# Ternary MLP: a quarter of the first product between two halves of the transposes, and a first tile that takes its weights piece by piece

**Profile.** How to read it: one execution, slowest core, us unless ns; L and a number is a source line. 1 busy time by engine, 2 the same in 40 slices (tenths; PEclk the granted TensorE clock), 3 DMA queues, 4 the chain that set the end, 5 groups by cost and what they waited for, 6 DMA issues and landing times. The chain is left out here.

```text
span 2491.1 us, 39313 instructions
## 1 busy us (share of the span) xinstructions
PE 2191.6 (88%) x12122; PEld 1821.0 (73%) x12123; DVE 1416.3 (57%) x3144; ACT 1038.7 (42%) x2327; POOL 403.6 (16%) x488
## 2 busy tenths in 40 slices
PE   5787787489998769999999999999699799999997
PEld 4565665367776657888888888888478578788785
DVE  4645636577775556778787777787542432422421
ACT  3755738144443444444444444444421322422421
POOL 0100101243441220000000000000116022322321
PEclk9999989789999889999999999999899899999998
DMA  6130312300000101011000110000412343533432
GB/s 181 39 87 18 90 43 56 135 1 0 0 0 1 40 13 43 22 35 30 18 25 24 32 30 17 26 26 5 156 35 36 122 122 59 136 75 59 105 56 40
DMA packets 60555, 126.97 MB, mean 51 GB/s; under 512 B 16144, under 2 KB 18704, under 8 KB 56864
## 3 DMA queue, kind: packets, MB, share of 16 engines
q1 hardware_dynamic: 46816, 97.41, 13.4%
q0 software_dynamic: 13632, 28.37, 6.3%
HBM read 79.04 MB, written 22.65 MB: 41 GB/s over the span
## 5 line engine op out<-in xcount | busy, mean ns | idle before, releaser
L2483 PE MATMUL e_psum<-e_w_hi,e_xt_hi 128*128 (+1 forms) x464 | 187.8, 405 | 13.1 <-DVE e_w_lo L2372 7.2
L2483 PE MATMUL e_psum<-e_w_hi,e_xt_lo 128*128 (+1 forms) x464 | 182.9, 394 | 0.0
L2483 PE MATMUL e_psum<-e_w_lo,e_xt_hi 128*128 (+1 forms) x464 | 182.7, 394 | 0.0
L1509 ACT ACTIVATE d_probs<-d_probs,d_low 128x128 f32<-128x128 f32 (+3 forms) x256 | 142.3, 557 | 76.3 <-DVE d_low L1597 76.2
L1626 DVE SCALAR_TENSOR_TENSOR x_res<-d_psum,d_rinv,x_res 128x512 f32<-128x512 f32 x256 | 172.8, 739 | 1.1 <-PE d_psum L1644 1.1
L364 DVE CUSTOM_DVE_ANT_0 a_masked<-a_psum,a_mask 128x256 f32<-128x256 f32 (+3 forms) x256 | 114.9, 487 | 102.5 <-PE a_psum L476 95.2
L488 PE MATMUL a_psum<-ident,a_probs 128*128 128x128 f32 x640 | 94.9, 303 | 64.4 <-DVE a_probs_t L379 37.5
L309 ACT ACTIVATE a_probs<-a_masked,a_low 128x256 f32<-128x256 f32 (+3 forms) x256 | 140.5, 561 | 8.7 <-DVE a_low L364 8.7
L2461 DVE TENSOR_TENSOR e_product<-e_gated,e_psum 128x512 f32<-128x512 f32 x54 | 37.1, 687 | 186.6 <-PE e_psum L2483 186.6
L488 PEld LDWEIGHTS a_psum<-ident,a_probs 128*128 128x128 f32 x640 | 81.2, 156 | 77.1 <-ACT a_probs_t L285 51.2
L2047 POOL MEMSET e_minus_half<- 128x4 f32 x1 | 0.1, 101 | 843.2 <-POOLq L68 843.2
(11 more groups left out here) (358 smaller groups left out, 6438.9 us busy)
## 6 DMA issues: line engine op xcount, KB each, us to landing
e_raw<-d_weights_dram SPq DMA_DIRECT2D x24, 1024.0 KB, 7.6
head_raw<-c_heads_dram SPq DMA_DIRECT2D x16, 768.0 KB, 4.4
a_q_stack<-a_qk_hi SPq DMA_DIRECT2D x32, 256.0 KB, 3.7
a_xn<-b_weights_dram SPq DMA_DIRECT2D x8, 1024.0 KB, 7.0
b_raw<-b_weights_dram SPq DMA_DIRECT2D x8, 1024.0 KB, 4.9
a_q_stack<-a_qk_lo SPq DMA_DIRECT2D x16, 256.0 KB, 4.4
d_z_even<-d_z_lo SPq DMA_DIRECT2D x64, 64.0 KB, 2.0
d_z_odd<-d_z_lo SPq DMA_DIRECT2D x64, 64.0 KB, 2.0
```

The costliest lines, as they stand in the source:

```text
L1509: act.activation(part, part, ACT.Exp, bias=low[:, n.off % 2, i:i + 1], scale=-1.0, accum_out=rowsum[:, n.off % 2, i:i + 1]).then_inc(exp_r ...
L2483: ins = pe.matmul(out, a, c, start=first and i == 0, stop=last and i == 2)
```

**Timings so far.**

| | before |
|---|---|
| median of 3 runs | 2495.02 us |
| the profiled execution | 2492.89 us, its span 2491.1 us |
| TensorE matmul busy | 2191.6 us (88%) |
| VectorE busy | 1416.3 us (57%) |
| ScalarE busy | 1038.7 us (42%) |
| GpSimd busy | 403.6 us (16%) |
| first product (L909), two groups of 256 matmuls | 103.5 and 103.0 us |
| second product (L929), two groups of 256 matmuls | 105.0 and 102.3 us |
| transposes of h (L920), 256 | 38.3 us |

**Reference program.**

```python
def absmax_quant(x):
    gamma = jnp.max(jnp.abs(x), axis=-1, keepdims=True)
    x_hat = jnp.clip(x * Q_B / gamma, -Q_B + EPS, Q_B - EPS)
    return x_hat * gamma / Q_B
def ternarize_weights(w):
    gamma = jnp.mean(jnp.abs(w))
    return jnp.sign(jnp.round(w / (gamma + EPS))) * gamma
def bitlinear(x, w):
    xn = layer_norm(x)
    return jnp.einsum('bsd,od->bso', absmax_quant(xn), ternarize_weights(w))
# w_fc: 2048 x 512, w_proj: 512 x 2048
h = bitlinear(x, w_fc)
h = jax.nn.gelu(h, approximate=False)
return bitlinear(h, w_proj)
```

**Patch.** On TensorE, `fc` is called for the quarters 0 to 2, then come groups 0 and 1 of `turn_h`, then quarter 3 of `fc`, then groups 2 and 3. ScalarE and VectorE have their parts in the same order: GELU and statistics of three quarters, the split of the first two groups, the fourth quarter, the other two groups. For tile 0 the new `first_fc` runs through the weights piece by piece on the outside and the quarters on the inside, and waits for one ternary piece at a time. VectorE splits the x of tile 0 after the second ternary piece instead of after the fourth.

```diff
 # ScalarE, step
                 if not last:
-                    gelu(t, par)
+                    gelu(t, par, (0, 1, 2))
                 if not first:
-                    keep_h(t - 1)
+                    keep_h(t - 1, (0, 1))
+                if not last:
+                    gelu(t, par, (3,))
+                if not first:
+                    keep_h(t - 1, (2, 3))
...
 # VectorE, ahead of the steps
-            ternary(FC, range(PIECES))
+            ternary(FC, (0, 1))
             keep_x_low(0, 0)
+            ternary(FC, (2, 3))
...
 # VectorE, step
                 if not last:
+                    h_statistics(t, par, (0, 1, 2))
+                if not first:
+                    keep_h_low(t - 1, (0, 1))
+                if not last:
+                    h_statistics(t, par, (3,))
                     h_variance(t, par)
                 if not first:
-                    keep_h_low(t - 1)
+                    keep_h_low(t - 1, (2, 3))
...
 # TensorE
+            def first_fc():
+
+                pe.wait_ge(xq_lo_ready, 1)
+                for k in range(KD):
+                    pe.wait_ge(tern_ready[FC], k + 1)
+                    for s in range(4):
+                        for part in (xq_hi, xq_lo):
+                            ins = pe.matmul(psum[:, s, :], part[:, 0, k, :], tern[FC][:, k, 512 * s:512 * s + 512],
+                                            start=k == 0 and part is xq_hi, stop=k == KD - 1 and part is xq_lo)
+                        if k == KD - 1:
+                            ins.then_inc(fc_ready, 1)
...
-            pe.wait_ge(tern_ready[FC], PIECES)
...
-                if not last:
-                    fc(t, par, first)
+                if first:
+                    first_fc()
+                elif not last:
+                    fc(t, par, (0, 1, 2))
                 if not first:
-                    turn_h(t - 1, 1 - par)
+                    turn_h(t - 1, 1 - par, (0, 1))
+                    if not last:
+                        fc(t, par, (3,))
+                    turn_h(t - 1, 1 - par, (2, 3))
```

More of the change, by code:

```diff
@@ L724, in keep_x, with gelu @@
                                ACT.Copy).then_inc(xq_hi_ready, 1)
-            def gelu(t, par):
-                for s in range(4):
+            def gelu(t, par, quarters):
+                for s in quarters:
                     act.wait_ge(fc_ready, 4 * t + s + 1)
@@ L735, in normalise_h, with keep_h @@
                                scale=h_rstd[:, par:par + 1]).then_inc(h_norm, 1)
-            def keep_h(t):
-                for s in range(4):
+            def keep_h(t, quarters):
+                for s in quarters:
                     act.wait_ge(h_turned, 4 * t + s + 1)
@@ L810, in keep_x_low, with h_statistics, h_variance @@
                                   xq_hi[:, par, :, :].bitcast(F32), ALU.subtract).then_inc(xq_lo_ready, 1)
-            def h_variance(t, par):
-                for s in range(4):
+            def h_statistics(t, par, quarters):
+                for s in quarters:
                     dve.wait_ge(gelu_ready, 4 * t + s + 1)
                     dve.bn_stats(h_stats[:, par, s, :], h[:, par, 512 * s:512 * s + 512]).then_inc(h_stat, 1)
+            def h_variance(t, par):
                 wait_apart(dve, h_stat, 4 * t + 4)
@@ L837, in h_quantise, with keep_h_low @@
                    .then_inc(hq_ready, 1)
-            def keep_h_low(t):
-                for s in range(4):
+            def keep_h_low(t, quarters):
+                for s in quarters:
                     dve.wait_ge(ht_hi_ready, 4 * t + s + 1)
@@ L900, in turn_x, with fc @@
                 ins.then_inc(x_turned, 1)
-            def fc(t, par, first):
+            def first_fc():
[8 more added lines that the diff above has]
+                            ins.then_inc(fc_ready, 1)
+            def fc(t, par, quarters):
                 pe.wait_ge(xq_lo_ready, t + 1)
-                for s in range(4):
-                    if not first:
-                        pe.wait_ge(gelu_ready, 4 * t + s - 3)
+                for s in quarters:
+                    pe.wait_ge(gelu_ready, 4 * t + s - 3)
                     for k in range(KD):
@@ L911, in fc, with turn_h @@
                     ins.then_inc(fc_ready, 1)
-            def turn_h(t, par):
+            def turn_h(t, par, quarters):
                 pe.wait_ge(hq_ready, t + 1)
-                for s in range(4):
+                for s in quarters:
                     if s >= 2:
```

**Outcome.** Run time went down by 0.62%.

The kernel after takes 2481.09 us (median of 5 runs, 2476.38 to 2484.91) against 2495.02 us before (5 runs, 2492.54 to 2502.4). The ratio is 0.9938, with a 95% interval of 0.9924 to 0.9951: faster by 0.6%, or 15.5 us by the ratio (12.2 to 19.0) and 13.9 us by the medians. The profiled execution took 2484.91 us.

What follows compares the result with a forecast made beforehand. The prediction took TensorE to set the pace in the ternary MLP. 13 steps x 1.4 = 18 us, less about 2, made 16 us gained and 2479 us, between 2472 and 2488; faster by over 0.3% had chance 0.86.

Steps and rivals of the forecast that it cites:

- the split is ready about when the quarter ends: Steady steps: VectorE splits the first two groups ahead of the fourth statistics, so b_ht_lo is ready about at the quarter's end.
- The slack of 0.25 us: Steady step: first transposes want the quantised h at 609.1, its last VectorE pass ends at 608.85, so 0.25 us are left.
- strongest way to a slower kernel: Late fourth quarter delays quantised h beyond its slack; TensorE waits about 1.5 us per step, 2498 us; chance of slower 0.03.
- The gain per step: Steady steps: 1.84 us of matmuls fill the 1.55 us stop in the transposes of h, 1.4 us gained per step.
- the 0.1 us: Kept per step for what remains of the stop and one more switch between transposes and matmuls.
- a loss of 0.3 to 2 us in the step of tile 1: Fourth quarter now stands behind the 7.5 us wait for h of tile 0: about 0.3 us lost, up to 2 at low clock.
- what step 15 wins is waited for again: Last step: no quarter to put between, and h of tile 15 comes at a time fixed by its first product.
- took off about 2 us: Deduction of about 2 us from the 18 us of the 13 steps.
- The first tile: Tile 0's product ends some 8 us earlier, but tile 1 starts after an unshortened GpSimd chain; nothing counted.
- The sum: Whole ternary MLP: 13 steps x 1.4 = 18 us, less about 2, is 16 us gained.
- all counts: The ternary MLP stage hands over to the next with no overlap, so its whole 16 us gain shows in the time.

**Why the prediction was right, and where its steps missed.**

**The main cause.** In each steady step of the ternary MLP, TensorE stood 1.55 us in the middle of the transposes of h, because the third group of them needs a PSUM bank that ScalarE and VectorE first have to empty. The change puts 1.84 us of matmuls of the next product there, and the stop is gone: the step went from 18.93 to 17.36 us, 20.5 us over 13 steps, and the stage (the whole ternary MLP, timed in the trace) from 350.8 to 331.5 us. With the new order alone, and the first tile as before, the kernel took 2481.09 us, the same as with the whole change. The Trainium skill, in Perfetto Trace Analysis, section Optimization Strategy, says that a gap that repeats on the engine that should be saturated can mean that SBUF or PSUM lacks room for the next tile. The trace agrees: two banks serve four groups, and the 1.55 us came back in every steady step. What more banks would have brought no run shows; the change fills the gap instead.

**It takes all three engines.** With the order changed on ScalarE and VectorE alone the stage took 342.9 us, with TensorE's order alone 376.6 us, and with both 331.2 us. The prediction said that the split is ready about when the quarter ends because VectorE does it ahead of the fourth statistics. That was a condition, and the run without it shows its price: the split stands behind the late quarter's GELU and statistics, and TensorE waits 2.42 us behind the quarter.

**The slack of 0.25 us was misread, and nothing is left of it.** The prediction's strongest way to a slower kernel was that the quantised h would come too late for the earlier transposes. It counted 0.25 us from the end of the last VectorE pass to the time at which the first transpose would start. But the first load for the transposes needs h too, and it starts 0.24 us ahead of them (610.71 and 610.95 us before). In a steady step of the profile after, the pass ends at 590.71 us and that load starts at 590.76 us, 0.05 us later. In the last tile, where TensorE visibly waits for h, the distance is as short: 778.07 and 778.13 us. In the step of tile 2 the load waited 0.33 us for h, and in the eleven steps behind it started 0.05 or 0.06 us behind the pass. So h comes just in time, and this wait is the next in line. That it costs hardly anything yet is luck: the prediction didn't see that its margin was gone.

**The gain per step was set a little low.** The prediction took the stop as 1.55 us, kept 0.1 us for what remains of it and for one more switch between transposes and matmuls, and came to 1.4 us per step. A step gained 1.57 us, 20.5 us in 13 steps in place of 18. One step in either trace tells which term was too small. Both parts of the 0.1 us are there, and together they are 0.19 us: from the quarter's start to the transpose behind it there are now 2.03 us (591.77 to 593.80) in place of 1.84 us. But the stop was worth more than its 1.55 us, which are counted from the modelled end of the eighth transpose. Before, the ninth transpose started 2.58 us behind the first (610.95 to 613.53); after, TensorE goes on to the quarter 0.79 us behind the first (590.98 to 591.77). The difference is 1.79 us, and less 0.19 us it is the 1.60 us which this step gained.

**Tile 1 went the other way.** The prediction counted a loss of 0.3 to 2 us in the step of tile 1, since the quarter there comes behind a long wait and no longer ahead of it. The stretch gained 0.7 us. From the first transpose of h to the second product it took 5.92 us in place of 4.91, as the prediction argued. But the low clock behind the long wait now falls on the quarter, and it ends sooner: the granted clock was 0.50 for 8.5 us from the first transpose before, and for 4.8 us after. The second product, whose first matmuls started 0.43 us apart before, starts them 0.23 us apart and takes 7.99 us in place of 9.68 to the next tile. The stop of 1.32 us between the two halves of the transposes has gone from this stretch; whether the clock rose sooner for that no run separates.

**The last tile cost more than nothing.** The prediction said that what step 15 wins is waited for again, so it counted neither a gain nor a loss there. TensorE does wait 2.53 us for the quantised h in place of 0.59 us, but what comes behind it runs at the low clock (the granted clock was 0.50 for 3.4 us), and the stretch lost 1.5 us. With the old order in that step alone the stage took 329.9 us in place of 331.5 us. All that lies outside the 13 steps lost 1.2 us together; the prediction took off about 2 us, for tile 1 alone.

**The first tile brings nothing, as counted.** With the piece by piece start alone the kernel took 2496.09 us, a ratio of 1.0004 (0.9995 to 1.0014). The first product of tile 0 ends some 7 us earlier, and TensorE waits 10.8 us in place of 3.9 us for the quantised x of tile 1, which comes through two GpSimd passes that nobody shortened.

**The sum.** The prediction had 16 us and 2479 us. The stage gained 19.3 us, and the time 13.9 us by the medians and 12.2 to 19.0 us by the interval. So the step that the stage's gain "all counts" did not come out in the times. The stage gains as much in both profiles of the whole change (331.5 and 331.3 us), while the untouched stages of one and the same program took 2139.5 us in one execution and 2151.6 us in another. The kernel with the new order alone has the same shortfall: its stage gained 19.6 us and its time 14.1 us. In two single executions on another chip there is hardly any: the whole change ran 21.9 us faster there, and the same with the last tile in the old order, whose stage gained 20.9 us, 20.2 us faster. Whether the untouched stages are 4 to 5 us longer on average with the new order the few profiles here can't tell; that stays open. That the forecast lies nearer to the measured time than to the stage's gain is chance as far as these runs go.

**What to carry to other kernels.**

When the engine that sets the pace stops at a buffer that two helpers have to empty, look for independent work of its own of about the length of the stop, and move the helpers' work in the same way: the move on TensorE alone made this kernel 26.9 us slower, and on all three engines 14.1 us faster. Before that, check which wait comes next in line, since the quantised h now arrives 0.05 us ahead of the load that needs it. And a step that ends in a wait for something with a fixed time, like the first and the last tile here, gains nothing from work done sooner; there the old order can be the better one.

**What the runs showed of the hardware that was not expected.**

With TensorE's order alone, the same stop of 2.42 us came in every steady step, and the clock fell behind every second one: windows of 19.8 us at a granted clock of 1.00 and of 21.2 us at 0.92 took turns through the stage. In the slow steps the first matmuls of the second product, behind the stop, start 0.43 us apart, in the others 0.23 us, about the ratio of the two levels of 1.2 and 2.4 GHz. Behind stops of 1.55 us in the kernel before, the clock stayed at 1.00 through all steady steps. So with a stop that is only 0.9 us longer every second step lost another 1.4 us; as the matmuls around the stop are in another order too, its length alone is not shown to be the cause. The Trainium skill, in TensorE: Matmul & The Clock Gate, section HAM oscillation — how this bites in real kernels, describes matmul loops whose waits let the gate close again in each round, so that the slow start is paid over and over; this run agrees, with two differences: its stops are shorter than the waits there, and the slow start is paid in every second round only.

The untouched attention stage took 457.4 us and 462.8 us in two executions of the same program, at a granted clock of 0.93 and 0.90 in its first 456 us. In a third, of the kernel in which only the first tile was changed, it took 461.4 us at 0.91. A gain of some microseconds is read from the stage's own start and end in the trace, and not from the difference of two spans.
